# A recommendation tower on one core: the layers run for three tiles of a block and the last tile of the block before

## What was changed

The layers of a block now take its first three tiles and the last tile of the block before: block 0 runs them over three tiles, blocks 1 and 2 over four, and the last block over four and then over its own last tile alone. Tile 3's turn, dense features and products stand behind the layers; in between stand the products of the second layer. Pick 9's lookup stands between tile 2's products and the layers. In the head, the first ids are broadcast to 128 partitions instead of 125, ids are asked for ahead of the wait for older tables, VectorE zeroes what matmuls zeroed, the one-hot matrices of block 0 are made in step with the tables, the lookups made ahead for block 0 go straight to their place, and the loads of the first layer's dense weights come earlier. VectorE's blocks are written out instead of looped, and on TensorE block 0 is. Left out below are the counts of buffers, ScalarE's order, which follows the same pattern, and the host's order of the output.

```diff
+FIRST_PARTS = [(0, TILES - 1)]
 PARTS = [(0, TILES)]
-LAST_PARTS = [(0, 3), (3, 1)]
+LAST_PARTS = [(0, TILES), (TILES - 1, 1)]
...
+    LAYERS_AT = (TILES - 1) * G_TILE
     def G_before(i, t):
-        return t * G_TILE + sum(len(TURNS) + 1 for first, tiles in parts(i) if first + tiles <= t)
+        return t * G_TILE + (len(TURNS) + 1 if t == TILES - 1 else 0)

     def G_turn(i, part):
-        first, tiles = parts(i)[part]
-        return G_before(i, first + tiles - 1) + G_TILE
+        return LAYERS_AT if part == 0 else G_USES
...
             def load_first(pick):
                 f = table_of(pick)
-                sp.dma_start(ids_of(-1, pick), ids_p[f:f + 1, 0:BLK].to_broadcast([RW, BLK])
+                sp.dma_start(first_ids[pick - SOON], ids_p[f:f + 1, 0:BLK].to_broadcast([P, BLK])
                              ).then_inc(first_in[pick - SOON], 16)
...
             for f in range(NPICK):
-                if f >= 2:
-                    sp.wait_ge(raw_in[f - 2], 2 * 16)
                 if f < KEPT:
                     load_first(SOON + f)
                 elif f < KEPT + WIDE:
                     load_wide(0, f - KEPT)
+                if f >= 2:
+                    sp.wait_ge(raw_in[f - 2], 2 * 16)
                 if RAW_AT[f] in RAW_AT[:f]:

                     sp.wait_ge(lo_done, RAW_AT.index(RAW_AT[f]) + 1)
                 load_table(f)
                 if f == 2:
                     sp.dma_start(idx[:, 1:, :], ids_g[:, 1:, :]).then_inc(idx_rest_in, 16)
-            next_wide(0, 2)
-            next_wide(0, 3)
-            sp.wait_ge(lo_done, 7)
-            for out, in_, loaded in [
-                    (wd[:, :], w_dense[0], wd_in), (wd_second, w_dense[1], wd_in),
-                    (last_in, last.to_broadcast([P, 2 * H2]), last_row_in)]:
-                sp.dma_start(out, in_).then_inc(loaded, 16)
-            load_dense(0)
-            next_wide(0, 4)
+                if f == NPICK - 1:
+                    sp.wait_ge(lo_done, 7)
+                    sp.dma_start(wd[:, :], w_dense[0]).then_inc(wd_in, 16)
+                    sp.dma_start(wd_second, w_dense[1]).then_inc(wd_in, 16)
+                if f >= KEPT + WIDE:
+                    next_wide(0, f - KEPT)
+            sp.dma_start(last_in, last.to_broadcast([P, 2 * H2])).then_inc(last_row_in, 16)
+            load_dense(0, dense_in, 0, TILES - 1)
+            load_dense(0, last_dense_in, TILES - 1, TILES)
             for out, in_ in [(b1_sb[:, :], b1),
                              (wp[0:PW, :, :], w_pairs.rearrange("(k p) n -> p k n", p=PW)),
                              (w2_sb[:, :, :], w2.rearrange("(k p) n -> p k n", p=P))]:
                 sp.dma_start(out, in_).then_inc(weights_in, 16)
             for i in range(NB):
-                for n in range(5 if i == 0 else WIDE, SOON if is_last(i) else NPICK + WIDE):
+                for n in range(SOON if i == 0 else WIDE, SOON if is_last(i) else NPICK + WIDE):
                     next_wide(i, n)
+                sp.wait_ge(dense_used, i + 1)
+                if i:
+                    load_dense(i, last_dense_in, TILES - 1, TILES)
                 if not is_last(i):
-                    sp.wait_ge(dense_used, i + 1)
-                    load_dense(i + 1)
-            sp.wait_ge(y_out, 16 * (NB - 1 + len(LAST_PARTS) + 1))
+                    load_dense(i + 1, dense_in, 0, TILES - 1)
+            sp.wait_ge(y_out, 16 * (NB + 1 + 1))

...
-            for f in range(5):
+            act.sem_inc(moved, KEPT)
+            for f in range(3):
                 make_hi(f)
             for pick in range(SOON, NPICK):
                 drain_pick(-1, pick)
-                make_hi(5 + pick - SOON)
-            make_hi(9)
-            move_kept(-1)
+                make_hi(3 + pick - SOON)
...
-            def layers(i, part, last):
-                if last and part:
+                if not last:
+                    make_hots(i, 9, NEXT)
+                    make_hots(i + 1, 0, 0, NEXT)
+                layers(i, 0)
+                layer_two(i, 0, 0)
+                if not last:
+                    layer_two(i, 0, 1)
+                drain_tile(dve, "dve", i, TILES - 1, copy)
+                if is_first(i):
...
+            for place in (*psG_all, emb_f[:, NF + 3:NW, :, :], emb_f[:, NF:NF + 2, 2:TILES, :]):
+                nc.vector.memset(place[:], 0.0).then_inc(zeros_made, 1)
...
                 make_lo(f)
                 if f < KEPT:
                     make_hots(-1, SOON + f, NEXT if f == 0 else 0)
-                elif f < KEPT + 3:
+                else:
                     make_hots(0, f - KEPT)
-                elif f == KEPT + 3:
-                    make_hots(0, 3, 0, NEXT)
-                    drain_tile(dve, "dve", 0, 0, copy)
-                    make_hots(0, 3, NEXT)
-            rest(0, False)
             dve.wait_ge(wd_in, 2 * 16)
             nc.vector.tensor_tensor(wd[:, :], wd[:, :], wd_second, ALU.add).then_inc(wd_done, 1)
-            with dve.Fori(0, NB - 2) as i:
-                work(i)
-                start_block(i + 1)
-            work(NB - 2)
-            start_block(NB - 1, last=True)
-            work(NB - 1, last=True)
+            rest(0, False, SOON)
+            for i in range(NB):
+                work(i, last=is_last(i))
+                if not is_last(i):
+                    start_block(i + 1, last=is_last(i + 1))
...
-            pe.wait_ge(zeros_made, 1)
-            for a in psG_all:
-                for half in range(2):
-                    nc.tensor.matmul(a[:, half * BLK:(half + 1) * BLK], zeros[:, 0:P], zeros,
-                                     start=True, stop=True)
+            pe.wait_ge(zeros_made, 4)
...
                     filled(i, done, part, "one", o)
-                if not is_last(i) or part:
-                    for n in range(parts(i)[part][1]):
-                        layer_two(i, part, n)

...
                 for n in range(3):
                     pick(i, n)
                 turn_tile(i, 0)
-                for n in range(3, SOON):
+                for n in range(3, SOON if last else SOON + 1):
                     pick(i, n)
+                turn_tile(i, 1)
+                all_copied(i, "pick", SOON - 1 if last else SOON)
+                pe.wait_ge(rows_done, 2)
+                pe.wait_ge(moved, i * KEPT + KEPT)
+                pe.wait_ge(dense_placed, 2 * i + 1)
+                pe.wait_ge(wd_done, 1)
+                products(i, 0, FIRST)
+                products(i, 0, SECOND)
+                all_copied(i, "tile", 1, FOURS - 1)
+                products(i, 1, FIRST)
                 if not last:
-                    pick(i, SOON)
-                turn_tile(i, 1)
-                for t in range(TILES):
-                    if t == 0:
-                        all_copied(i, "pick", SOON - 1 if last else SOON)
-                    else:
-                        all_copied(i, "tile", t, FOURS - 1)
-                    if t == 0:
-                        pe.wait_ge(rows_done, 2)
-                        pe.wait_ge(moved, i * KEPT + KEPT)
-                        pe.wait_ge(dense_placed, i + 1)
-                        pe.wait_ge(wd_done, 1)
-                    products(i, t, FIRST)
-                    if t < TILES - 1:
-                        if not last:
-                            for n in KEPT_AT[t]:
-                                pick(i, n)
-                        if t and not ends(i, t):
-                            turn_tile(i, t + 1)
-                        if not last:
-                            for n in KEPT_AT[t]:
-                                copied(i, "pick", n)
-                    products(i, t, SECOND)
-                    if ends(i, t):
-                        layers(i, ends(i, t)[0])
-                        if t < TILES - 1:
-                            turn_tile(i, t + 1)
-                            layer_two(i, 0, 0)
+                    pick(i, 7)
+                    pick(i, 8)
+                turn_tile(i, 2)
+                if not last:
+                    copied(i, "pick", 7)
+                    copied(i, "pick", 8)
+                products(i, 1, SECOND)
+                all_copied(i, "tile", 2, FOURS - 1)
+                products(i, 2, FIRST)
+                products(i, 2, SECOND)
+                if not last:
+                    pick(i, 9)
+                layers(i, 0)
+                layer_two(i, 0, 0)
+                if not last:
+                    layer_two(i, 0, 1)
+                turn_tile(i, TILES - 1)
+                if is_first(i):
+                    layer_two(i, 0, 2)
+                    free_bank(i, 0, "two", 3)
+                    pe.sem_inc(bank_full[fills(i)[0, "two", 3][0]], 1)
+                elif not last:
+                    layer_two(i, 0, 2)
+                    layer_two(i, 0, 3)
+                else:
+                    layer_two(i, 0, 1)
+                all_copied(i, "tile", TILES - 1, FOURS - 1)
```

(204 more changed lines are left out.)

30 lines of the change are left out of this document (11 added, 19 removed).

## What the kernel has to compute

```python
def reference(r_dense_features, ids, tbl_0, ..., tbl_25, W_top1, b_top1, W_top2, b_top2, W_top3):
    e = jnp.stack([tbl_0[ids[:, 0]], ..., tbl_25[ids[:, 25]]], axis=1)
    combined = jnp.concatenate([r_dense_features[:, None, :], e], axis=1)      # 27 x 128 a sample
    inter = jnp.einsum('bnd,bmd->bnm', combined, combined)
    z = jnp.concatenate([r_dense_features, inter[:, triu_i, triu_j]], axis=1)  # 351 pairs
    h = jnp.concatenate([z, r_dense_features], axis=1)
    h = jnp.maximum(h @ W_top1 + b_top1, 0.0)     # 607 -> 512
    h = jnp.maximum(h @ W_top2 + b_top2, 0.0)     # 512 -> 256
    return h @ W_top3                             # 256 -> 1
```

## Baseline

| what | value |
|---|---|
| median of 3 runs | 402.18 us (402.03 to 403.64) |
| the profiled execution's own time | 398.5 us |
| its span in the profile | 396.3 us |
| TensorE matmul busy | 365.3 us (92%) |
| GpSimd busy | 274.4 us (69%) |
| VectorE busy | 253.7 us (64%) |
| ScalarE busy | 145.3 us (37%) |
| mean granted TensorE clock | 0.974 of full |

### Profiler output for the unedited kernel

The page is one execution under the profiler, slowest core; times in us unless marked ns, Lnnn a source line. Parts: engine busy times, 40 slices in busy tenths (PEclk is TensorE's granted clock), DMA queues, the critical chain, the costliest instruction groups (busy, mean ns, idle before and its releaser), DMA issues.

```text
span 396.3 us, 9085 instructions
## 1 busy us (share of the span) xinstructions
PE 365.3 (92%) x3463; PEld 288.3 (73%) x3463; DVE 253.7 (64%) x567; ACT 145.3 (37%) x277; POOL 274.4 (69%) x260
## 2 busy tenths in 40 slices
PE   6889599897399999999899999999899999999996
PEld 2666478786385778898784788888774888886785
DVE  3599699586051489967652499967651599463353
ACT  2146753433041424243351424244350424452231
POOL 5778789777777755777777766777777757777100
PEclk9699899999599999999999999999999999999999
DMA  6789982232222233424322243423322242222000
GB/s 154 213 228 239 254 204 77 65 103 77 53 55 53 81 96 79 113 71 99 83 55 53 74 109 82 124 57 105 79 55 54 76 113 73 55 56 54 14 2 0
DMA packets 18531, 36.53 MB, mean 92 GB/s; under 512 B 6020, under 2 KB 6789, under 8 KB 18490
## 3 DMA queue, kind: packets, MB, share of 16 engines
q1 hardware_dynamic: 9720, 19.13, 17.9%
q0 software_dynamic: 8192, 16.79, 17.6%
q10 hardware_dynamic: 578, 0.01, 0.1%
HBM read 35.90 MB, written 0.01 MB: 91 GB/s over the span
## 4 chain that ended last, share of the span: by engine, by line
PE 42%; POOL 40%; issue 12%; DMA 3%; DVE 1%; ACT 0%; DVEq 0%
POOL rows L461 40%; PE bank L837 11%; PE bank L849 7%; PE psG L774 6%; PE bank L751 4%; PE bank L753 4%; PE psG L801 3%; PE bank L784 3%; DMA rows<-tbl,idx 3%; PE bank L761 2%; PE bank L819 1%; DVE dots L589 1%; PE psG L819 1%; DMA idx<-ids_g 0%; DVE spare L672 0%
## 5 line engine op out<-in xcount | busy, mean ns | idle before, releaser
L461 POOL DMA_INDIRECT rows<-tbl,idx x256 | 274.2, 1071 | 93.3 <-issue 76.8
L751 PE MATMUL bank<-onehot,hi 125*128 125x512 f32 x336 | 136.1, 405 | 10.9 <-DVE onehot L609 7.2
L753 PE MATMUL bank<-onehot,lo 125*128 125x512 f32 x336 | 133.8, 398 | 0.0
L609 DVE TENSOR_SCALAR onehot<-ids_wide,const 125x512 fp32r<-125x512 int32 x304 | 128.5, 485 | 7.2 <-DMA ids_wide<-ids_p 6.1
L470 ACT COPY emb<-bank 128x512 f32<-128x512 f32 x72 | 59.5, 896 | 107.1 <-PE bank L753 101.4
L751 PEld LDWEIGHTS bank<-onehot,hi 125*128 125x128 f32 x336 | 64.8, 193 | 29.7 <-DVE onehot L609 7.3
L753 PEld LDWEIGHTS bank<-onehot,lo 125*128 125x128 f32 x336 | 64.7, 193 | 13.0
L774 PE MATMUL psG<-emb 128*58 128x52 f32 x2048 | 59.7, 219 | 2.0 <-DVE wd L693 1.7
L774 PEld LDWEIGHTS psG<-emb 128*58 128x58 f32 x2048 | 57.9, 136 | 4.7 <-issue 4.4
L589 DVE COPY dots<-psG 32x416 f32<-32x416 f32 x64 | 37.9, 593 | 28.0 <-PE psG L774 23.5
L470 ACT COPY dots<-psG 32x416 f32<-32x416 f32 x64 | 31.7, 495 | 48.5 <-PE psG L774 41.2
(11 more groups left out here) (46 smaller groups left out, 203.6 us busy)
## 6 DMA issues: line engine op xcount, KB each, us to landing
ids_wide<-ids_p SPq DMA_DIRECT2D x36, 256.0 KB, 3.4
rows<-tbl,idx POOLq DMA_INDIRECT x256
dots<-tbl SPq DMA_DIRECT2D x5, 448.0 KB
dense_sb<-dense SPq DMA_DIRECT2D x4, 256.0 KB, 2.8
wp<-w_pairs SPq DMA_DIRECT2D x1, 702.0 KB
dots<-tbl SPq DMA_DIRECT2D x1, 560.0 KB
pairs<-tbl SPq DMA_DIRECT2D x1, 560.0 KB
w_sb<-w SPq DMA_DIRECT2D x1, 512.0 KB
```

The source lines that it names most:

```text
L461: pool.indirect_dma_start(rows[slot(t, n)][:, k, :], None, tables[GATHERED[n * FOUR + k]], bass.IndirectOffsetOnAxis(idx[:, i * TILES + t, ...
L609: nc.vector.tensor_scalar(onehot[:, n % RING, :], ids_of(i, pick), row_no[chunks(pick)][:, k:k + 1], None, ALU.is_equal).then_inc(hot_made, 1)
L751: nc.tensor.matmul(out[:, :], hi[f][:, k, :], onehot[:, hot % RING, :], start=(k == 0), stop=False)
L753: nc.tensor.matmul(out[:, :], lo[f][:, k, :], onehot[:, hot % RING, :], start=False, stop=(k == CHUNKS[f] - 1)).then_inc(hot_free, 1)
```

## Timing with the edit

The kernel now needs 1.1% less time.

The changed kernel takes 398.10 us (median of 4 runs, 397.59 to 399.29) against 402.62 us for the kernel before (median of 4): the ratio is 0.9889, 95% interval [0.9857, 0.9921]. It is 1.1% or 4.5 us faster, a third of the 12.4 us that were forecast, and above the range of 384 to 397 us. Ratios and their intervals compare fast executions of two kernels, so they need not be the quotient of the medians, which are over all executions.

The account below looks back on a forecast made before the run. It took TensorE and GpSimd's gathers to bound the kernel together, with block 3's tile 2 becoming the limit. Gathers ending 16.8 us earlier, less 4.4 us of added layers, gave a 12.4 us gain: 390 us, range 384 to 397.

Parts of the forecast that it names:

- the 12.4 us that were forecast: Whole kernel: the gain left from gathers ending 16.8 us earlier, less 4.4 us of layers moved into the last block.
- Tile 3's turn goes behind the layers and finds its rows there: Tile 3's transposes, mostly block 0's: moved well over 15 us later, avoiding most of TensorE's 10.8 us of row waits.
- GpSimd no longer pauses: Gathers after block 1's first two tiles: no pause until 151.87 us, so they run unbroken from 103.6 us on.
- the other side: Tile 3's later transposes release row buffers late; GpSimd pauses 5 us or more in three blocks, about 405 us; slower 0.04.
- A tile takes 20.6 us, eleven tiles behind 103.6 us end at 330.2 us: Gathers up to block 3's tile 2: the last gather ends at 330.2 us instead of 347.01, 16.8 us earlier.
- The gathers alone set the limit, so their pace gives the time: Block 3's tile 2 becomes the limit, as the last block has no lookups ahead; its gathers come 16.8 us earlier.
- One more tile of layers in the last block costs 4.4 us: Last block, behind the limiting tile: 1.7 us of second layer and about 2.7 us of first layer are added.
- The head's earlier ids save mostly what the gathers take back: Head: the earlier ids save mostly time that the gathers then take back; no size was given.

## Afterwards

### Why the prediction was wrong in its size

**The cause of the measured outcome.** After the change two chains of work reach block 3's tile 2 within 4 us of each other, the gathers on GpSimd and TensorE's own instructions, and neither could give 12 us. The gathers need 21.2 us for a tile, so the last one for that tile started landing 6.1 us earlier than before (340.95 us instead of 347.01) and not 16.8, and from there to the end the kernel takes 5.9 us longer. TensorE's own work comes there only just ahead of the rows: it waited 2.4 us. With a quarter of the gathers left out from block 0's tile 2 on, GpSimd stood idle for 68.2 us and the kernel was no faster against the kernel before (ratio 0.9933) than with all of them (0.9889). With TensorE's products started 12 us earlier instead, its waits for gathered rows rose from 2.4 to 8.8 us, and the ratio was 0.9856, with an interval of 0.9743 to 0.9969 that includes the change's. With both done at once the ratio was 0.9707, 12 us under the kernel before in that set (398.95 times 0.0293 is 11.7). The changed kernel was not timed in that set, so its distance from these three rests on ratios; within the set, adding one edit to the other took 7.9 us (with the gathers left out second) and 10.6 us (with TensorE's earlier start second) off the median. Where the 4.5 us of the timed executions lie is not shown: in the two traces the 6.1 and the 5.9 us cancel, and the profiled execution of the kernel before was itself 4 us faster than its timed ones.

Point by point:

- *Tile 3's turn goes behind the layers and finds its rows there.* Right. TensorE's waits for rows fell from 10.8 to 2.4 us, and what is left is a wait for block 3's tile 2, where the forecast had put it.
- *GpSimd no longer pauses.* Nearly right. Its waits for TensorE went from 14.2 us in three to 1.2 us in one, at block 3's tile 1: the later turn of block 2's tile 3, at 297.8 us, released those buffers just too late. This is the mechanism that the forecast named for the other side, with 1.2 us instead of 15.
- *A tile takes 20.6 us, eleven tiles behind 103.6 us end at 330.2 us.* This is the step that failed first and costs the most. The 20.6 us are half of the time from 151.87 us, the start of a tile's first gather, to 193.13 us, the start of the next tile's last one. That is 31 gathers and not 32; the two tiles end where the gather behind them starts, at 194.71 us in the trace of the kernel before:

```profile
193.13 1.28 POOL L461 DMA_INDIRECT rows<-tbl,idx  x1 [0.30 <-issue]
194.71 0.95 POOL L461 DMA_INDIRECT rows<-tbl,idx  x1 [0.30 <-issue]
```

  So a tile took 21.4 us there, and eleven of them behind 103.6 us end at 339.2 us, 7.8 us earlier than before instead of 16.8. Less the 4.4 us for the added layers that is a gain of 3.4 us. Of the 10.75 us between the forecast's 330.2 and the measured 340.95 us, 9.0 are this. The other 1.7 are a start 2.7 us later and a pause of 1.2 us, less 2.2 us because a tile took 21.2 us and not 21.4 (11 tiles from 107.3 to 341.9 us, less the pause; in the kernel before 20.8, from 104.6 to 347.9 us, less 14.2 us of pauses). The head does not explain the later start: in six profiled executions block 0's gathers ended between 100.4 and 107.3 us, and the four with the new head stand at both ends of that range.
- *The gathers alone set the limit, so their pace gives the time.* They did end last, but only by the 2.4 us of the wait, and this step failed too: the forecast calls TensorE busy almost throughout and never adds up its arrival at block 3's tile 2. It came there at 339.6 us, and the wait for rows was over at 343.5 us:

```profile
339.61 1.53 PE L778 MATMUL bank<-const,rows 128*128 128x128 f32 x12
343.52 1.12 PE L778 MATMUL bank<-const,rows 128*128 128x128 f32 x4 [2.38 <-DMA rows<-tbl,idx]
```

  The forecast had the rows there at 332.8 us (330.2 and 2.6 to land). Had they come then, TensorE would not have been there to take them for another 7 us, and the end would have moved by an estimated 3 us, the wait of 2.4 us and the slower clock behind it.
- *One more tile of layers in the last block costs 4.4 us.* The stretch from the last gather of block 3's tile 2 to the end grew by 5.9 us. Part of the rest is the products behind the wait, which took 6.23 us at a granted clock of 0.65 and 5.28 us in the kernel whose head casts the late tables as they land.
- *The head's earlier ids save mostly what the gathers take back.* The wording held and the sign did not. The new head made TensorE's products start later, at 78.6 instead of 73.1 us. ScalarE now casts the high part of a late table only after draining the lookup before it, so ScalarE, VectorE and TensorE wait in turn, about 4 us at each of three tables. The gathers hid it: the new order of the layers with the head of the kernel before has the ratio 0.9880, the same as the whole change.

A few lines of the changed kernel's timeline show that turn-taking (start us, us, engine, line, operation, what; in brackets the idle time before it and what ended it):

```profile
51.88 1.02 ACT L469 COPY emb<-bank 128x512 f32<-128x512 f32 x1 [7.28 <-PE bank L770]
52.70 1.26 ACT L469 CAST hi<-dots 125x1280 fp32r<-125x1280 f32 x1
53.99 1.49 DVE L609 TENSOR_TENSOR lo<-dots,hi 125x1280 fp32r<-125x1280 f32 x1 [4.97 <-ACT hi L469]
...
56.03 0.47 PE L768 MATMUL bank<-onehot,hi 125*128 125x512 f32 x1 [4.19 <-DVE onehot L622]
```

The drain waits 7.28 us for TensorE's last lookup, the cast follows the drain, and TensorE then idles 4.19 us until the cast, the low part and the one-hot matrix are made.

Three things stay open. The traces do not place the 4.5 us of the gain. The kernel before took 393.5 to 403.6 us over all its runs; the spread of block 0's gathers suggests the head as the place, but no run isolates it. And why the new head alone is 0.6% faster in the old order of the layers was not found.

### What to carry to other kernels

When a wait is removed, add up both chains to the next place where they meet: the time at which the data will be there, and the time at which the engine that wants it can be there without that wait. The later of the two is the forecast, and when they lie a few microseconds apart, neither a faster producer nor a faster consumer shows a clear gain alone (0.9933 and 0.9856 here), while both together do (0.9707, where the change alone has 0.9889). When a pace is read from starts, count the steps between them: from the first gather of one tile to the last of the next there are 31 and not 32, which made 20.6 us of 21.4 and put a sum over eleven tiles 9 us too low.

### What the runs showed of the hardware

The gathers that GpSimd issues slow down beside VectorE's one-hot matrices and beside little else. If each gather of the changed kernel after 110 us is put down to the VectorE instruction that it overlaps longest, those beside a one-hot matrix (71 of them) have a mean of 1.12 us, those beside VectorE's copies of products (31) 0.943 us, and those beside nothing (30) 0.941 us; the other groups lie between 0.94 and 1.04 us. With the one-hot matrices 8 columns wide, the 72 gathers beside them had a mean of 0.942 us. The Trainium skill, page "SBUF — State Buffer", section "Who interferes with whom", says that VectorE in its two-port modes, which `tensor_scalar` can enter when its operands meet their conditions, and GpSimd lock one pair of SBUF ports against each other, and that VectorE outside these modes, with at most one SBUF input, does not contend. The trace agrees in kind: the one-hot matrices are a `tensor_scalar` from SBUF to SBUF, and the copies of products out of PSUM left the gathers at 0.943 us. In the stream that runs almost without pauses more gathers fell beside one-hot matrices, 71 against 61 in the kernel before, and the mean rose from 999 to 1018 ns.

In every kernel with the new order of the layers TensorE stood idle 3.2 to 3.7 us at the jump back of its loop from block 1 to block 2, with nothing in the profile to wait for; in the kernel before that loop also held block 0, and its largest such gap was 0.3 us. It lies on TensorE's chain; no run isolates its cause.
